# Another order of steps inside the rounds of a causal attention kernel

## The diff under test

Only the two lists change; the work of every step stays as it is. In even rounds Q0 and Q1 stand next to each other, and so do Q2 and Q3; M4 and M5 move ahead of Q2, and some of the later M and S change places. In odd rounds V0 and V1 move ahead of T1, Y0 and the first S; T1 and Y0 come after S3 and O0; and the late M are spread among the S. Each engine has the new order, and the banks of the shared ring are dealt out by it. B and C keep their order to each other.

```diff
@@ def step_order(r, first, last)
-    even = "M0 M1 Q0 M2 Q1 M3 S0 C0 Q2 M4 S1 M5 Q3 S2 M6 S3 M7 S4 M8 S5 O0 S6 M9 S7 S8 M10 S9 M11 O1 B0 R0 S10 S11"
-    odd = "M0 M1 T0 T1 M2 M3 Y0 M4 V0 M5 S0 S1 M6 V1 S2 M7 S3 S4 O0 S5 M8 M9 C0 S6 M10 Y1 S7 S8 M11 O1 S9 R0 S10 B0 S11"
+    even = "M0 M1 M2 Q0 Q1 M3 M4 M5 S0 S1 Q2 Q3 C0 S2 M6 S3 M7 S4 M8 S5 S6 O0 S7 M9 B0 S8 S9 M10 M11 O1 S10 R0 S11"
+    odd = "M0 M1 T0 M2 V0 M3 V1 M4 M5 S0 S1 S2 M6 S3 T1 M7 S4 C0 B0 M8 O0 Y0 M9 S5 S6 S7 M10 Y1 M11 S8 S9 O1 S10 R0 S11"
```

## What the kernel has to compute

```python
def attention(inputs, W_qkv, W_out):            # inputs: layernorm(x), 2 x 1024 x 128
    qkv = inputs @ W_qkv                        # W_qkv: 128 x 3072
    q, k, v = split(qkv, 3); each to (b, l, 16, 64)
    score = einsum('bihd,bjhd->bijh', q, k) / 8
    masked = score * mask + 1e30 * (mask - 1)   # causal mask
    wmat = softmax(masked, axis=2)
    out = einsum('bijh,bjhd->bihd', wmat, v)    # 2 x 1024 x 1024
    return out @ W_out                          # W_out: 1024 x 128
x = x + layernorm(attention(layernorm(x), W_qkv, W_out))
x = x + layernorm(experts(layernorm(x)))
```

## Baseline

| | before |
|---|---|
| median of 3 runs | 676.11 us (675.07 to 676.73) |
| profiled execution | 677.3 us, span 675.6 us |
| PE busy | 554.7 us, 82% of the span |
| DVE busy | 477.6 us, 71% |
| POOL busy | 382.6 us, 57% |
| ACT busy | 333.3 us, 49% |

### Profiler output for the unedited kernel

The page is one execution under the profiler, slowest core; times in us unless marked ns, Lnnn a source line. Parts: engine busy times, 40 slices in busy tenths (PEclk is TensorE's granted clock), DMA queues, the critical chain, the costliest instruction groups (busy, mean ns, idle before and its releaser), DMA issues. The chain is left out here.

```text
span 675.6 us, 17363 instructions
## 1 busy us (share of the span) xinstructions
PE 554.7 (82%) x5898; PEld 452.7 (67%) x5899; DVE 477.6 (71%) x1376; ACT 333.3 (49%) x725; POOL 382.6 (57%) x387
## 2 busy tenths in 40 slices
PE   1788999999999999999999999999999706049890
PEld 0446696968778696968677786969688606039780
DVE  7677788796978788787969787887875484004562
ACT  1444656465565656464655656564645223026450
POOL 8006666767676666767676666667678250722344
PEclk9767999999999999999999999999999855559995
DMA  4424234150505133240405051331400040654430
GB/s 116 94 59 95 53 80 95 30 108 26 121 0 129 27 94 71 59 105 16 106 24 121 5 125 43 79 84 45 95 19 26 1 127 1 247 163 150 156 121 14
DMA packets 36274, 52.83 MB, mean 78 GB/s; under 512 B 4192, under 2 KB 24195, under 8 KB 36240
## 3 DMA queue, kind: packets, MB, share of 16 engines
q1 hardware_dynamic: 34704, 49.21, 29.4%
q0 software_dynamic: 1536, 3.19, 1.3%
HBM read 12.66 MB, written 6.90 MB: 29 GB/s over the span
## 5 line engine op out<-in xcount | busy, mean ns | idle before, releaser
L348 POOL TENSOR_TENSOR probs_lo<-probs 128x1024 f16<-128x1024 f32 (+2 forms) x250 | 279.5, 1151 | 5.3
L529 ACT ACTIVATE probs<-banks 128x512 f32<-128x512 f32 (+3 forms) x384 | 173.4, 490 | 134.6 <-PE banks L605 130.4
L591 PE MATMUL banks<-K,T 128*128 128x512 f32 (+3 forms) x384 | 148.6, 418 | 12.8 <-DVE mx_half L413 10.8
L343 POOL TENSOR_SCALAR_AFFINE_SELECT probs<-probs 128x512 f32<-128x512 f32 x64 | 41.2, 644 | 190.1 <-ACT probs L529 190.1
L603 PE MATMUL banks<-T,K 128*128 128x512 f32 (+3 forms) x384 | 145.8, 388 | 1.0 <-DMA T<-ml 1.0
L413 DVE CUSTOM_DVE_ANT_0 junk<-banks,mask_rows 128x512 bf16<-128x512 f32 (+3 forms) x256 | 119.9, 487 | 15.4 <-PE banks L591 12.9
L605 PE MATMUL banks<-T,K 128*128 128x512 f32 (+3 forms) x384 | 129.9, 347 | 0.0
L620 PE MATMUL banks<-v_hi,probs 128*128 128x65 bf16 x1152 | 113.1, 195 | 3.4 <-DVE probs_lo L486 3.4
L622 PE MATMUL banks<-v_lo,probs 128*128 128x64 f16 x1152 | 112.5, 194 | 0.0
L620 PEld LDWEIGHTS banks<-v_hi,probs 128*128 128x128 bf16 x1152 | 104.9, 98 | 11.1 <-issue 7.4
L624 PE MATMUL banks<-v_hi,probs_lo 128*128 128x65 bf16 x1152 | 112.1, 193 | 0.0
(11 more groups left out here) (133 smaller groups left out, 757.8 us busy)
## 6 DMA issues: line engine op xcount, KB each, us to landing
T<-q_lo SPq DMA_DIRECT2D x32, 256.0 KB, 3.8
T<-T SPq DMA_DIRECT2D x32, 256.0 KB, 4.8
K<-K SPq DMA_DIRECT2D x32, 256.0 KB, 5.0
w_now<-weights SPq DMA_DIRECT2D x24, 322.0 KB, 2.7
xs_rows<-blank SPq DMA_DIRECT2D x8, 390.0 KB, 2.7
W<-in_L_attn_W_qkv_dram SPq DMA_DIRECT2D x16, 192.0 KB, 4.1
weights<-in_L_ffn_W_dram SPq DMA_DIRECT2D x8, 256.0 KB, 2.6
aux<-xs_rows SPq DMA_DIRECT2D x1, 1584.0 KB, 8.0
```

The lines of the kernel that those rows point to most:

```text
L348: pool.tensor_tensor(probs_lo[:, s, part], probs[:, s, part], probs_hi[:, s, part], ALU.subtract).then_inc(s_plo, 1)
L529: act.activation(probs[:, s, OFF[j] + c:OFF[j] + c + w], ps_s[:, n % RING_S, 0:w], ACT.Exp, scale=SCALE).then_inc(s_exp, 1)
L591: pe.matmul(ps_m[:, n % RING_M, 0:w], T1[:, b, s, P * i:P * i + P], K1[:, b, s, c:c + w], start=True, stop=True).then_inc(full["M"], 1)
```

## On the chip

The edit saved 1.4% of the run time.

The changed kernel took 667.23 us (median of 4 runs, 665.07 to 668.35), the kernel before 676.42 us beside it (675.07 to 678.23): a ratio of 0.9857, 95% interval 0.9827 to 0.9886, so 9 us faster. The profiled execution has a span of 666.6 us against 675.6.

What follows compares the result with a forecast made beforehand. TensorE was taken to set the attention's time. Of 1.45 us of waits per even round some 0.7 would stay, saving about 0.7 us in 15 rounds, 10 us: 666 us predicted, between 658 and 676 us.

Steps and rivals of the forecast that it cites:

- The waits in the even round: Even rounds of the attention: TensorE's waits fall from 1.45 us to some 0.7 us, a saving of about 0.7 us each.
- The rival: Even rounds: adjacent projections take both shared banks, the second pair waits 0.9 us each, about 681 us; slower given 0.10.
- No new wait in the even round: Even rounds: later maxima pieces should find their banks free, leaving only waits of about 0.3 and 0.4 us before projections.
- The same gain in all 15 even rounds, 10 us: The 15 even rounds that project: each saves about 0.7 us, 10 us in all.
- The odd rounds have no wait to lose: Odd rounds: TensorE shows no wait now and none was found in their new order; no gain was counted.

## Afterwards

### Why the prediction was right on the sum, and where its steps missed

The change made the kernel 9 us faster (667.23 us, ratio 0.9857), about a microsecond from the forecast of 666 us. The main cause is that TensorE no longer waits so long for VectorE in the even rounds: ahead of the projections the idle time fell from 12.3 to 6.6 us, ahead of the maxima from 8.5 to 0.5 us. This was shown by taking the cause of these waits away: with VectorE's remainders cut to 64 of 512 columns, the old order took 653.16 and the new order 655.60 us. Where there is hardly a remainder to wait for, the new order has no advantage. With the new list of the even rounds alone the kernel took 669.11 us (ratio 0.9877, 0.9849 to 0.9905).

- **The waits in the even round: right.** The forecast was 0.3 us ahead of the second pair's first projection and 0.4 ahead of its second, where one wait of 0.89 us had been, and none ahead of the eighth piece of the maxima. The trace has 0.27, 0.30 and none. The sum of what an even round gains was put at 0.7 us; the round shown went from 15.92 to 15.26 us. The rival, 0.9 us for each projection and a slower kernel, did not come about, because three pieces of the maxima and two score pieces stand between the pairs of projections while the first remainder is taken.
- **No new wait in the even round: wrong.** The sixth score piece now stands behind ScalarE's copies for the keys: its weight load waits 0.50 us, of which some 0.2 show in TensorE's time (0.46 us from the matmul ahead of it instead of 0.24). So the 0.88 us of waits that went made the round only 0.66 us shorter. All such waits come to 7.1 us of idle weight loads.
- **The same gain in all 15 even rounds, 10 us: wrong, 7.9 us.** Twelve of them gained 0.5 to 0.7 us. Two gained nothing, because TensorE reached their end earlier and waited there for the DMA that copies the keys (1.25 and 0.73 us). With the new list of the even rounds by itself the attention ended 7.25 us earlier.
- **The odd rounds have no wait to lose: wrong.** This was read off TensorE's matmul rows, which show no idle time there. The weight loads do: the first one of the output projection sat idle 0.39 us, in 12 places, while ScalarE copied the turned outputs. Swapping this step with the values' projection in the old order, and nothing else, gave 674.09 us (ratio 0.9959, 0.9947 to 0.9972), of which the traces put 2.3 us in the 14 odd rounds that have this step. The whole odd list, with its last round kept full, gave 674.17 us and 3.3 us in these rounds. With both lists changed these rounds gave 2.8 us, a term that the forecast put at nothing. The Trainium skill, "Trainium Kernel Development and Optimization", section "Performance Expectations", says that matmul busy time is a bad metric for how close a kernel is to roofline, because matmuls are pipelined, and names the busy share of the weight loads as one of the better ones. Here it was an idle time of the weight loads, 0.39 us, that the matmul rows did not have.
- **The last round: not looked at.** It has no maxima and no values' projection to fill the time in which the row maxima come by DMA. Once the turning of the second half and the output projection had been moved back, TensorE waited 2.07 us there, and the 3 us behind it ran at a granted clock of 0.50. With these two steps put ahead of the scores in that round alone, the wait was 0.16 us, the attention ended 3.06 us earlier (2.55 of them in that round), and the kernel took 664.13 us (ratio 0.9817, 0.9792 to 0.9843).
- **So the sum came out right in part by luck, as errors cancel.** In the profiled executions the attention ended 9.65 us earlier. The even rounds gave 7.9 us where 10 had been forecast. The 14 odd rounds with the output projection gave 2.8 us, and the first odd round 1.75, where nothing had been forecast; the latter is the clock (0.75 instead of 0.50 from 61 to 64 us), and that the order caused it is not shown. The last round took back 2.35 us, and the stretch behind its last score 0.4.
- **The two lists together.** The attention ended 7.25 us earlier with the even list alone and 3.78 with the odd list alone and its last round full. Together that would be 11.0; with both and the last round full it is 12.7. Of these 1.7 us, 1.1 lie behind the last score piece (14.27 us from there to the experts before the change, 14.58 and 14.66 with one list each, 13.86 with both); why was not settled.

### What to carry to other kernels

When several engines follow one list of steps and share few buffers, work out for each step who must have read the buffer before, and put into the gap the steps whose inputs are ready; then look at the rounds that leave steps out, the first and the last, because an order that is full in the middle can have a hole there. Read the weight loads' waits beside the matmuls': a wait of a few tenths of a microsecond in every round can stand in the one and not in the other. An order that removes a wait for one engine delays another one's share of the list, here the exponentials behind the copies, so count every engine's queue before adding up the gain.

### What the hardware showed

An idle time of 2.07 us of TensorE, in the last round, was followed by about 3 us at a granted clock of 0.50. In the kernel with the short remainders an idle time of 2.06 us at the same place was followed by 3 us at 1.00. In both the engine had run at 1.00 up to the idle time. From the turn of the maxima to the last score piece the two took 14.66 and 13.35 us, and 12.11 us where the gap had been filled: the gap alone cost 1.24 us, and with the lower clock 2.55 us. Which of the two an execution gets was not settled.

The clock differs at the start as well: in the first odd round the granted clock from 61 to 64 us was 0.50 in the kernel before and 0.93 with two steps of the odd rounds swapped, and the round took 15.37 and 13.80 us. That the swap is the reason is not shown: with the old order and the short remainders it was 0.94. A comparison of single executions to a microsecond has to look at the clock of each stretch first.

The profile put the wait ahead of the output projection's weight load down to "issue", that is to nothing that it could see. The row of ScalarE's copy shows what was behind it:

```profile
213.32 0.60 ACT L534 ACTIVATE oT<-banks 128x512 f32<-128x512 f32 x1 [0.57 <-PE banks L631]
```

It ended at 213.92 us, inside the idle time from 213.76 to 214.15; the swap, which took this wait away, confirms it. The Trainium skill, "TensorE: Matmul & The Clock Gate", section "Architectural detail: the array is 16× 32×32, not 1× 128×128", says that TensorE's queue can pull a weight load ahead of matmuls in flight. The rows fit this: the load waits 0.39 us while the matmuls ahead of it still run, and only a part, about 0.16 us a round by the swap, becomes TensorE's loss.
